# A graph network's first stage: the index tables turned first and through two PSUM banks, the root taken ahead of the last loads, sixteen small loads issued by SyncE

**Trace summary.** How to read it: one execution, slowest core, us unless ns; L and a number is a source line. 1 busy time by engine, 2 the same in 40 slices (tenths; PEclk the granted TensorE clock), 3 DMA queues, 4 the chain that set the end, 5 groups by cost and what they waited for, 6 DMA issues and landing times. The chain is left out here.

```text
span 5410.9 us, 74514 instructions
## 1 busy us (share of the span) xinstructions
PE 3190.8 (59%) x15690; PEld 2490.1 (46%) x15690; DVE 3363.7 (62%) x11850; ACT 2682.0 (50%) x6869; POOL 3853.0 (71%) x3733
## 2 busy tenths in 40 slices
PE   2545555546634664365777465676689966555554
PEld 2545455534423442354666454554455544444442
DVE  6587555568878775575333686333477767666665
ACT  0105666648856886385222376333355554444443
POOL 4777777767766777497777465777677767777777
PEclk9999999999987887698899787888765568888887
DMA  2336787768854775366777676777677743333332
GB/s 62 77 75 207 237 240 239 232 147 250 251 158 151 228 224 175 114 205 190 214 213 213 235 265 211 198 215 211 185 206 209 205 137 106 97 97 97 100 97 74
DMA packets 846208, 953.70 MB, mean 176 GB/s; under 512 B 161164, under 2 KB 570097, under 8 KB 845827
## 3 DMA queue, kind: packets, MB, share of 16 engines
q1 hardware_dynamic: 729280, 765.55, 45.0%
q0 software_dynamic: 112896, 179.36, 14.9%
q10 hardware_dynamic: 3906, 7.49, 0.4%
HBM read 534.20 MB, written 423.34 MB: 177 GB/s over the span
## 5 line engine op out<-in xcount | busy, mean ns | idle before, releaser
L1029 POOL DMA_INDIRECT t_alpha<-gsm_raw,gsm_edge_idx x392 | 386.1, 985 | 165.7 <-issue 118.9
L533 POOL DMA_INDIRECT sort_xd<-in_x_dram,kept_dst_idx x392 | 379.7, 969 | 140.3 <-issue 118.5
L2104 POOL DMA_INDIRECT mss_xs<-t_x,kept_idx_a x392 | 377.0, 962 | 143.9 <-issue 118.8
L2096 POOL DMA_INDIRECT out_dram<-mss_o,kept_scat_idx x392 | 392.2, 1000 | 119.3 <-issue 118.4
L1960 POOL DMA_INDIRECT gs_xs<-t_z,kept_idx_a x392 | 380.5, 971 | 135.6 <-issue 119.2
L1021 POOL DMA_INDIRECT gsm_raw<-t_al,kept_idx_b x392 | 379.3, 967 | 124.1 <-issue 119.2
L1548 POOL DMA_INDIRECT asc_xs<-t_t,kept_idx_a x392 | 369.9, 944 | 135.7 <-issue 112.2
L1850 POOL DMA_INDIRECT gs_xs<-t_t,kept_idx_b x392 | 369.9, 944 | 134.6 <-issue 119.2
L535 POOL DMA_INDIRECT sort_xs<-in_x_dram,kept_src_idx x392 | 379.2, 967 | 119.5 <-issue 118.5
L1221 PE MATMUL gsm_hp<-kept_w,gsm_zT 128*128 128x128 f32 x1568 | 254.5, 311 | 351.2 <-ACT gsm_zT L1087 351.0
L216 PE MATMUL gs_tp<-kept_ident,gs_xs 128*128 128x128 f32 x784 | 274.5, 367 | 247.5 <-DMA gs_xs<-t_t,kept_idx_b 183.4
(11 more groups left out here) (536 smaller groups left out, 11126.9 us busy)
## 6 DMA issues: line engine op xcount, KB each, us to landing
t_t<-sort_o SPq DMA_DIRECT2D x66, 792.0 KB
t_x<-gsm_o SPq DMA_DIRECT2D x196, 264.0 KB
sort_x<-in_x_dram SPq DMA_DIRECT2D x66, 768.0 KB
gsm_x<-t_t SPq DMA_DIRECT2D x196, 256.0 KB
t_z<-gsm_z SPq DMA_DIRECT2D x196, 256.0 KB
out_dram<-gsm_o SPq DMA_DIRECT2D x196, 256.0 KB, 3.0
t_t<-l_o SPq DMA_DIRECT2D x49, 528.0 KB, 3.1
t_xsrc<-asc_xs SPq DMA_DIRECT2D x98, 264.0 KB, 2.3
```

The costliest lines, as they stand in the source:

```text
L533: pool.indirect_dma_start(xd[u][:, j, :], None, A["x"], bass.IndirectOffsetOnAxis(K["dst_idx"][:, c:c + 1], 0)).then_inc(gathered[u], 16)
L1029: pool.indirect_dma_start(T["alpha"], bass.IndirectOffsetOnAxis(edge_idx[:, c:c + 1], 0), raw[:, c, :], None).then_inc(scattered[u], 16)
L2096: pool.indirect_dma_start(T["out"], bass.IndirectOffsetOnAxis(K["scat_idx"][:, c:c + 1], 0), o[u][:, j, :], None, bounds_check=N - 1, oob_ ...
L2104: pool.indirect_dma_start(xs[u][:, j, :], None, T["x3"], bass.IndirectOffsetOnAxis(K["idx_a"][:, c:c + 1], 0)).then_inc(gathered[u], 16)
```

**Old kernel.**

| what | value |
|---|---|
| time, median of 3 | 5423.98 us (5420.58 to 5424.94) |
| the profiled execution's own time | 5412.6 us |
| its span | 5410.9 us |
| mean granted TensorE clock | 0.848 of full speed |
| busy, of the span: PE / DVE / ACT / POOL | 59% / 62% / 50% / 71% |
| busy in the first 20 us: PE / DVE / ACT | 1.09 / 13.14 / 0.00 us |
| busy from 20 to 40 us: PE / DVE / ACT | 0.04 / 7.12 / 2.16 us |
| busy from 40 to 62 us: PE / DVE / ACT | 9.42 / 10.06 / 0.00 us |
| DMA, mean busy share in these three stretches | 0.54, 0.05, 0.00 |
| first instruction of the second stage | 62.02 us |

**Computes.**

```python
edge_index = jnp.stack([src, dst])
x = _layernorm(x + _L0_gnn_ref(x, edge_index, W, att, bias))
x = _layernorm(x + _L1_gnn_ref(x, Wq, Wk, Wv, Wo, edge_index))
x = _layernorm(x + _L2_gnn_ref(x, edge_index, W0, b0, W1, b1))
x = _layernorm(x + _L3_gnn_ref(x, edge_attr_3, edge_weight, src, dst, 100000, ...))
# in the last layer, for each edge:
rhat = edge_vec / (jnp.linalg.norm(edge_vec, axis=-1, keepdims=True) + 1e-12)
w = (silu(silu(emb @ mlp_w0 + mlp_b0) @ mlp_w1 + mlp_b1) @ mlp_w2 + mlp_b2)
out_s = msg_s @ W_out0 / f32(2 * MUL) ** 0.5
out_v = jnp.einsum('nmc,mk->nkc', msg_v, W_out1) / f32(2 * MUL) ** 0.5
```

**Change tried.** The tables go through two banks in turn, in the order scatter row, source, target, last-edge flag, unit vectors; the turn of a table waits for the copy of the table two before it. VectorE copies the first four and makes the integer indices between the sum of squares and its wait for the root. ScalarE takes the root after its attention loads. Sixteen of its loads behind that (the last layer's MLP weights and biases, the output weights) are issued by SyncE, after its own stores of the stage; ScalarE keeps the load of the up table, now behind the root.

```diff
--- before.py
+++ after.py
@@ -250,7 +250,7 @@
         wo0 = sb("wo0", [P, 2, MUL])
         pw = ps("pw", [P, 4, P])
         pw2 = ps("pw2", [P, 4, P])
-        pt = ps("pt", [P, 4, P])
+        pt = [ps(f"pt{v}", [P, 4, P]) for v in range(2)]
         chain_v = sem("chain_v")
         chain_g = sem("chain_g")
         pads_set = sem("pads_set")
@@ -310,6 +310,18 @@
                          same8[0:rows].rearrange("p b i -> p (b i)")).then_inc(cont_stored, 16)
             sp.wait_ge(ew_loaded, 48)
             sp.dma_start(T["ew"][0:1, :].rearrange("a (p f) -> (a p) f", f=CHUNKS), ew[:]).then_inc(ew_stored, 16)
+            sp.wait_ge(zeros_set, 1)
+            for half in range(2):
+                rows_of = slice(64 * half, 64 * half + 64)
+                sp.dma_start(K["m1"][rows_of, rows_of], A["L3_gnn_mlp_w1"]).then_inc(small_loaded, 16)
+                sp.dma_start(K["m2"][rows_of, half, :], A["L3_gnn_mlp_w2"]).then_inc(small_loaded, 16)
+                sp.dma_start(K["mb0"][rows_of, :], A["L3_gnn_mlp_b0"].rearrange("(c a) -> c a", a=1)).then_inc(small_loaded, 16)
+                sp.dma_start(K["mb1"][rows_of, :], A["L3_gnn_mlp_b1"].rearrange("(c a) -> c a", a=1)).then_inc(small_loaded, 16)
+            for q, (part, row) in enumerate([(0, 0), (0, MUL), (1, 0), (1, 0)]):
+                name = ["L3_gnn_W_out0", "L3_gnn_W_out1"][part]
+                sp.dma_start(wo0[q * MUL:(q + 1) * MUL, 0, :], A[name][row:row + MUL, :]).then_inc(small_loaded, 16)
+            for q, row in enumerate([0, MUL, MUL, MUL]):
+                sp.dma_start(wo0[q * MUL:(q + 1) * MUL, 1, :], A["L3_gnn_W_out1"][row:row + MUL, :]).then_inc(small_loaded, 16)
             sp.wait_ge(ew_stored, 16)
             sp.wait_ge(cont_stored, 32)
 
@@ -338,24 +350,11 @@
                 for s in range(2):
                     act.dma_start(att8[h * HC:(h + 1) * HC, 4 * s + h:4 * s + h + 1],
                                   att[0, h, s * HC:(s + 1) * HC].rearrange("(c a) -> c a", a=1)).then_inc(small_loaded, 16)
-            for half in range(2):
-                rows_of = slice(64 * half, 64 * half + 64)
-                act.dma_start(K["m1"][rows_of, rows_of], A["L3_gnn_mlp_w1"]).then_inc(small_loaded, 16)
-                act.dma_start(K["m2"][rows_of, half, :], A["L3_gnn_mlp_w2"]).then_inc(small_loaded, 16)
-                act.dma_start(K["mb0"][rows_of, :], A["L3_gnn_mlp_b0"].rearrange("(c a) -> c a", a=1)).then_inc(small_loaded, 16)
-                act.dma_start(K["mb1"][rows_of, :], A["L3_gnn_mlp_b1"].rearrange("(c a) -> c a", a=1)).then_inc(small_loaded, 16)
-
+
+            act.wait_ge(sumsq_ready, 1)
+            nc.scalar.activation(rnorm[:], sq[:, :, 0], ACT.Sqrt).then_inc(norm_ready, 1)
             act.wait_ge(up_built, 80)
             act.dma_start(wts[:, 5, :], T["up"]).then_inc(small_loaded, 16)
-
-
-            for q, (part, row) in enumerate([(0, 0), (0, MUL), (1, 0), (1, 0)]):
-                name = ["L3_gnn_W_out0", "L3_gnn_W_out1"][part]
-                act.dma_start(wo0[q * MUL:(q + 1) * MUL, 0, :], A[name][row:row + MUL, :]).then_inc(small_loaded, 16)
-            for q, row in enumerate([0, MUL, MUL, MUL]):
-                act.dma_start(wo0[q * MUL:(q + 1) * MUL, 1, :], A["L3_gnn_W_out1"][row:row + MUL, :]).then_inc(small_loaded, 16)
-            act.wait_ge(sumsq_ready, 1)
-            nc.scalar.activation(rnorm[:], sq[:, :, 0], ACT.Sqrt).then_inc(norm_ready, 1)
 
         N_SMALL = 2 * HEADS + 8 + 1 + 8 + 1
 
@@ -389,30 +388,32 @@
             link(dve.scalar_tensor_tensor(out=scat[0:rows], in0=scat[0:rows], scalar=float(NO_ROW), in1=cur[0:rows],
                                           op0=ALU.mult, op1=ALU.max))
             dve.sem_inc(chunkify, 1)
+            blocks = [(scat, scatB[:]), (srow, srcB[:]), (cur, K["dstB"][:]), (final, K["lastB"][:])] + \
+                     [(rhatR[:, c], K["rhatB"][:, c, :]) for c in range(3)]
+
+            def take(first, last):
+                for n in range(first, last):
+                    dve.wait_ge(pe_done, n + 1)
+                    dve.tensor_copy(blocks[n][1].rearrange("p (r b) -> p b r", b=4), pt[n % 2][:, :, 0:rows]).then_inc(pe_used, 1)
             dve.wait_ge(vec_loaded, 48)
             link(dve.tensor_tensor(sq[:], vec[:], vec[:], ALU.mult))
             link(dve.tensor_tensor(sq[:, :, 0], sq[:, :, 0], sq[:, :, 1], ALU.add))
             dve.tensor_tensor(sq[:, :, 0], sq[:, :, 0], sq[:, :, 2], ALU.add).then_inc(sumsq_ready, 1)
+            take(0, 4)
+            for tile in (K["scat_idx"], K["src_idx"], K["dst_idx"]):
+                link(dve.memset(tile[:], 0))
+            dve.wait_ge(pe_used, 4)
+            dve.tensor_copy(K["scat_idx"][:, 0:CHUNKS], scatB[:])
+            dve.tensor_scalar(K["src_idx"][:, 0:CHUNKS], srcB[:], float(N - 1), None, ALU.min)
+            dve.tensor_scalar(K["dst_idx"][:, 0:CHUNKS], K["dstB"][:], float(N - 1), None, ALU.min)
             dve.wait_ge(norm_ready, 1)
             link(dve.tensor_scalar(rnorm[:], rnorm[:], 1e-12, None, ALU.add))
             link(dve.reciprocal(rinv[:], rnorm[:]))
             for c in range(3):
                 link(dve.tensor_tensor(rhatR[:, c].rearrange("p b i -> p (b i)"), vec[:, :, c], rinv[:], ALU.mult))
-
             dve.sem_inc(chunkify, 1)
-
-            blocks = [(cur, K["dstB"][:]), (scat, scatB[:]), (srow, srcB[:]), (final, K["lastB"][:])] + \
-                     [(rhatR[:, c], K["rhatB"][:, c, :]) for c in range(3)]
-            for n, (_, out) in enumerate(blocks):
-                dve.wait_ge(pe_done, n + 1)
-                dve.tensor_copy(out.rearrange("p (r b) -> p b r", b=4), pt[:, :, 0:rows]).then_inc(pe_used, 1)
+            take(4, 7)
             dve.wait_ge(pe_used, len(blocks))
-            for tile in (K["scat_idx"], K["src_idx"], K["dst_idx"]):
-                link(dve.memset(tile[:], 0))
-            dve.tensor_copy(K["scat_idx"][:, 0:CHUNKS], scatB[:])
-
-            dve.tensor_scalar(K["src_idx"][:, 0:CHUNKS], srcB[:], float(N - 1), None, ALU.min)
-            dve.tensor_scalar(K["dst_idx"][:, 0:CHUNKS], K["dstB"][:], float(N - 1), None, ALU.min)
 
             dve.wait_ge(w_loaded, 16 * 12)
             dve.wait_ge(small_loaded, 16 * N_SMALL)
@@ -443,13 +444,13 @@
             pe.wait_ge(ident_ready, 1)
             pe.wait_ge(chunkify, 1)
             n = 0
-            for src in [cur, scat, srow, final, rhatR[:, 0], rhatR[:, 1], rhatR[:, 2]]:
-                if n:
-                    pe.wait_ge(pe_used, n)
+            for src in [scat, srow, cur, final, rhatR[:, 0], rhatR[:, 1], rhatR[:, 2]]:
+                if n > 1:
+                    pe.wait_ge(pe_used, n - 1)
                 if n == 4:
                     pe.wait_ge(chunkify, 2)
                 for b in range(4):
-                    tr = nc.tensor.transpose(pt[:, b, :], src[:, b, :], K["ident"][:])
+                    tr = nc.tensor.transpose(pt[n % 2][:, b, :], src[:, b, :], K["ident"][:])
                 tr.then_inc(pe_done, 1)
                 n += 1
             pe.wait_ge(chunkify, 3)
```

**Effect.** Change in run time: -0.36%.

| | before | after |
|---|---|---|
| time, median of 8 | 5423.42 us (5420.58 to 5425.73) | 5403.89 us (5393.07 to 5410.74) |
| ratio, with 95% interval | | 0.9964 (0.9955 to 0.9972), so 15 to 24 us less |
| profiled execution, its span | 5410.9 us | 5391.0 us |
| VectorE's wait for the root | 12.54 us | none |
| up weights scaled (start) | 54.68 us | 37.21 us |

The kernel is 19.5 us faster. In the profiled pair the first stage is 18.6 us shorter and all that follows it is 1.3 us shorter.

The account below looks back on a forecast made before the run. The prediction took VectorE's chain to bound the first stage, up to a barrier: 12.5 us of the wait for the root plus turns hidden behind copies make 17.2 us, 5424.0 - 17.2 = 5406.8 us, range 5401 to 5413 us.

Parts of the forecast that it names:

- VectorE stands 12.5 us for a root whose operands are ready, because ScalarE issues all its loads first: First stage: VectorE has the sum of squares at 19.96 us, then stands 12.54 us; table load starts at 30.29 us.
- VectorE as the bound of the whole stage: First stage, ending in a barrier ahead of the first gather at 62.83 us: VectorE bounds it from 10.6 us on.
- The index tables fill what is left of the wait: VectorE, first stage: four tables by 24.1 us, memsets and conversions 2.4 us, at the norm about 26.5 us without waiting.
- The root is there at 23.0 us: ScalarE, first stage: last attention load done at 20.75 us, then table load 1.28 us and root 0.88 us.
- With two banks the copies go at 1.1 us each: VectorE's table copies, first stage: about 1.1 us each, where a 0.84 us copy followed a 1.21 us bank wait.
- SyncE's sixteen loads are not last: First stage: they start near 16.6 us and, at 0.6 us each, are issued by 27 us.
- Every later stage starts that much sooner: Behind the first stage's barrier: all later stages start 17.2 us sooner, so 5424.0 us becomes 5406.8 us.
- The loss that was feared: Later stages give back the gain and 12 us more, about 5436 us; chance 0.02 slower by over 0.2%.
- 12.5 us for the root's wait and 4.7 us for the turns: First stage: split of the 17.2 us gain, 12.5 from the wait for the root, the rest from turns hidden behind copies.

**Why the prediction was right.**

The main cause: the first stage is one chain of VectorE's work that all later work waits for at a barrier, and this chain got 17 to 18 us shorter. VectorE had stood 12.5 us for a square root that ScalarE took only behind all its loads; now the root is there in time and the index work fills what was the wait. The rest came from two PSUM banks, which hide TensorE's turns behind VectorE's copies. In the trace the second stage begins at 43.4 us in place of 62.0 us, what follows takes 5347.6 us in place of 5348.9 us, and the time fell by 19.5 us (15 to 24 us by the interval of the ratio; 17.2 us were forecast, 5406.8 us against 5403.89 us measured).

Point by point:

- *VectorE stands 12.5 us for a root whose operands are ready, because ScalarE issues all its loads first.* Right, and so it was ScalarE's row of issues that set the stage's length from 20 to 32.5 us, where the prediction opens with VectorE as the bound of the whole stage. With the root moved ahead alone the wait fell to 2.0 us, the stage by 9.3 us and the time by 8.6 us. Of the table load the Trainium skill ("ScalarE: Activation LUTs", section "What ACT_TABLE_LOAD costs") says that it takes about 1.28 us, and with a drain 2.66 us in all at a switch of tables. The trace agrees on the load, 1.28 us; the root began 0.01 us behind it, so 2.66 us show nowhere here at this first load.
- *The index tables fill what is left of the wait.* Right, and the time at which VectorE comes to the root (forecast 26.5 us, measured 26.52 us, without a wait) is so close by luck: VectorE had the sum of squares at 20.53 us and not at 19.96 us, as its first data came 0.6 us later, and the first four copies took 3.7 us from there and not 4.1 us. With the root put back to its late place and this filling kept, VectorE waited 6.0 us and the stage was still 12.0 us shorter than before.
- *The root is there at 23.0 us.* Missed: it was there at 24.16 us, since ScalarE's eight attention loads took 4.95 us to issue in place of 3.79 us while SyncE issued its own. It cost nothing, as VectorE came 2.4 us later.
- *With two banks the copies go at 1.1 us each.* Right in kind, a little dear: with the banks alone the seven copies took 6.6 us in place of 13.2, as two tables stood ready in the banks and the last turn ran at the higher clock. In the changed kernel the last three copies took 2.9 us (34.26 to 37.18 us), at the lower clock; the forecast had 3.3 us. There the stretch from the first turn of the unit vectors to the up weights took 4.1 us, where the forecast had about 4.5 us.
- *SyncE's sixteen loads are not last.* Right: they are all issued by 25.7 us. With them given back to ScalarE, behind the root, they were issued by 30.3 us, the chain from the first copy to the up weights was as long (16.75 and 16.79 us), and the kernel took 5405.81 us. By the Trainium skill ("Trainium Kernel Development and Optimization", section "Key Constraints"), issuing from several engines saves only the sequencer's issue time. That agrees: here the issue time was off the path once the root stood ahead of it.
- *Every later stage starts that much sooner.* Right. In five kernels with the second stage starting at 43.4, 44.9, 50.0, 52.7 and 55.1 us, against 62.0 us, the time fell by 19.5, 16.5, 10.8, 8.6 and 5.7 us. The loss that was feared, later stages that give the gain back, did not show: they took 5347.6 us in place of 5348.9 us.
- *The 2.3 us between the gains of 17.2 and 19.5 us.* The scaling of the up weights came 17.5 us sooner. In the profiled execution 1.2 us more came from TensorE's work behind it, with transposes of the weights at 0.66 us for four; in two further traces of the same kernel they took 1.1 us, so the change does not bring it each time, and how many of the eight timed executions had it isn't known. The whole difference is inside the interval of 15 to 24 us and stays open.
- *12.5 us for the root's wait and 4.7 us for the turns.* The sum held, this split did not come out. Made alone, the early root moves the second stage by 9.3 us and the two banks by 6.9 us. One after the other it is 6.9 us for the banks, 5.1 us more for the index work put into the wait, and some 5.2 us more for the early root, 17.2 us together. The sum held because it followed the chain's last waits with all parts in place.

**What to carry to other kernels.**

In a set-up stage ahead of a barrier, look for an engine with one short piece of work that others wait for, standing behind a row of issues in its own queue: taking the root ahead of the last seventeen loads made the stage 9.3 us shorter by itself. Then walk the chain again with all edits in place, since two edits that shorten the same wait are worth less together than each alone; what was moved off the path to make room (the loads to another engine) may bring nothing by itself. A gain ahead of a barrier passes on whole if what follows has the same length in both traces, so compare that length before looking for other causes.

**What the runs showed of the hardware that I had not expected.**

**The granted clock before its first record is no measurement.** The granted clock is TensorE's clock as the profile reports it, 1.00 for 2.4 GHz and 0.50 for 1.2 GHz. Its mean is 0.755 in the first trace of the changed kernel and 0.849 in the second, of the same program. The view by stretches shows where they part (columns: stretch, length, then busy time and instructions of PE, PEld, DVE, ACT and POOL, granted clock, DMA share, GB/s). The first trace of the changed kernel:

```profile
36.00:40.00 4.00, 1.88 (x12) 1.16 (x10) 1.86 (x5) 0.00 (x0) 0.00 (x0) 0.98 0.01 2
40.00:48.00 8.00, 0.00 (x0) 0.00 (x0) 4.90 (x19) 0.00 (x0) 3.61 (x4) 0.50 0.08 20
80.00:120.00 40.00, 18.58 (x88) 18.23 (x88) 38.12 (x93) 4.60 (x12) 30.86 (x31) 0.50 0.33 77
```

and the second trace of it:

```profile
80.00:120.00 40.00, 18.38 (x87) 18.04 (x86) 38.12 (x93) 4.60 (x12) 30.86 (x31) 1.00 0.34 70
```

From 80 to 120 us one reads 0.50 and the other 1.00, and yet a matmul takes 211 ns in both (18.58 / 88 and 18.38 / 87). By that TensorE ran at the same clock in both, 1.2 GHz. The second trace reads 1.00 in every stretch up to 1170 us and 0.96 from there to 1400 us, so a reading of 1.00 ahead of the first recorded change says nothing. So the durations of like matmuls (0.66 us for four transposes at 2.4 GHz, 1.1 us at 1.2 GHz) tell the clock here, and the mean of the page doesn't tell a faster kernel from a slower one. The Trainium skill ("TensorE: Matmul & The Clock Gate", section "Part 1: The HAM clock gate (the "warmup" mystery)") warns that the clock's trace events on this chip have been seen to be unreliable, and that the point where the clock rises differs from run to run of one kernel. This case agrees on both: the first trace had twelve transposes in a row from 33.1 us and 2.4 GHz at 37.5 us, the two others of this kernel had the same row and stayed at 1.2 GHz.

**ScalarE issues its loads more slowly while SyncE issues too.** ScalarE issued the same eight attention loads in 3.75 to 3.79 us in the five traces in which SyncE had none of the sixteen loads beside them, and in 4.95, 5.14 and 4.83 us in the three in which it had. SyncE shows no such slowing: it issued its own at 0.60 us each beside ScalarE's, where ScalarE alone took up to 0.62 us for the same loads. The cause was not tried.

**One and the same kernel runs at two levels some 10 us apart.** The part of the program behind the first stage took 5348 to 5351 us in four traces (the kernel before and three of the changed one) and 5357 to 5361 us in four others (one part of the change alone, or undone). The kernel is not the reason. Of 29 executions of the kernel before that were timed together one took 5410.78 us and the others 5417.25 to 5426.27 us; its profiled execution took 5412.6 us against a median of 5423.42 us. Of eight executions of the changed kernel the profiled one took 5393.07 us and the others 5403.3 to 5410.7 us. The longer time is the usual one. The four long traces come from one chip and the last two short ones from another, but one of the 29 executions on the first chip was short too; what decides between the levels is not shown. The two groups of traces differ in one thing that the lists by tile show (minimum, median and maximum ns of one instruction, then first and last start); the changed kernel:

```profile
L1851 POOL DMA_INDIRECT gs_xs<-t_t,kept_idx_b x392: 940/944/986, 3342.8 to 3830.9; - x196
```

and the one with the early root alone:

```profile
L1850 POOL DMA_INDIRECT gs_xs<-t_t,kept_idx_b x392: 941/947/989, 3357.3 to 3846.2; - x196
```

A gather has a median of 944 ns in the first and 947 ns in the second. Over the nine rows of 392 such indirect transfers of GpSimd the busy time is 3410.6 to 3413.8 us in the four short traces and 3420.1 to 3421.4 us in the four long ones. The means of the two groups are 8.8 us apart, where the stretch behind the first stage is 10.2 us apart. What makes the 3 ns is open. Spans of executions at different levels aren't to be compared to within 10 us, while starts inside the first stage are.
